# A graph network kernel: VectorE's path loop written as straight code with two register sets

## The edit

The loop over 8 paths a turn (`Fori`, with copies of the loaded registers, an add held over from one turn to the next, and a cleared product tile that feeds the first held-over add) becomes 64 paths of straight code for each group. There are two sets of 24 registers. Set 0 is loaded ahead of a group; after path 2, 10, 18, ... of a group the other set is loaded for the next eight paths. The coefficient's column is now a constant, and the three segment numbers of a path are copied just ahead of its product.

```diff
-            segs = [dve.alloc_register(f"seg{k}") for k in range(3 * U)]
-            held_to = dve.alloc_register("held_to")
-            GROUP_STEPS = 2 * NPATH + 2
-            COPY_TURNS = 4
+            segs = [[dve.alloc_register(f"seg{h}_{r}") for r in range(3 * U)] for h in range(2)]
+            at = {}
+            GROUP_STEPS = 2 * NPATH
             for g in range(NG):
                 k = g % 2
-                dve.load(segs, path_i[:, 0:3 * U])
-
-                dve.memset(prod[(U - 1) % 4], 0.0).then_inc(S["path_step"], 1)
-                dve.reg_mov(held_to, 0)
+                dve.load(segs[0], path_i[:, 0:3 * U])
                 dve.wait_ge(group_loaded[k], 2 * GT * 16 * (g // 2 + 1))
...
-                with dve.Fori(0, NPATH // U) as q:
...
-                    steps = q * (2 * U) + (GROUP_STEPS * g + 1)
-                    copy_segments(0, 3)
-                    product(0)
-                    add(U - 1, dve.snap(held_to, min_val=0, max_val=(SEGS - 1) * EXT), steps)
-                    for j in range(1, U):
-                        if j <= COPY_TURNS:
-                            copy_segments(3 + (3 * U - 3) * (j - 1) // COPY_TURNS, 3 + (3 * U - 3) * j // COPY_TURNS)
-                        product(j)
-                        add(j - 1, at[3 * j - 1], steps + 2 * j)
-                        if j == COPY_TURNS:
-                            dve.reg_mov(held_to, segs[3 * U - 1])
-                            dve.load(segs, path_i[:, bass.ds(q * (3 * U) + 3 * U, 3 * U)])
-                add(U - 1, dve.snap(held_to, min_val=0, max_val=(SEGS - 1) * EXT), GROUP_STEPS * (g + 1) - 1)
+                def product(n):
+                    src, edge, at[n] = (dve.snap(segs[n // U % 2][3 * (n % U) + r], min_val=0, max_val=(SEGS - 1) * EXT)
+                                        for r in range(3))
+                    dve.scalar_tensor_tensor(
+                        prod[n % 4].rearrange("p (t s) -> p t s", s=EXT), part(x_src[k], src),
+                        coef[:, n:n + 1], part(x_edge[k], edge), ALU.mult, ALU.mult).then_inc(S["path_step"], 1)
+
+                def add(n):
+
+                    to = part(msg[k], at[n])
+                    dve.wait_ge(S["path_step"], GROUP_STEPS * g + (2 * n + 1))
+                    dve.tensor_tensor(to, to, prod[n % 4].rearrange("p (t s) -> p t s", s=EXT), ALU.add
                                       ).then_inc(S["path_step"], 1)
+                for n in range(NPATH):
+                    product(n)
+                    if n:
+                        add(n - 1)
+                    if n % U == 2 and n + U < NPATH:
+                        turn = n // U + 1
+                        dve.load(segs[turn % 2], path_i[:, turn * (3 * U):(turn + 1) * (3 * U)])
+                add(NPATH - 1)
```

More of the change, by code:

```diff
@@ L956, in _ @@
                     dve.wait_ge(S["group_zeroed"], g)
[L958 to L962, removed]
-                                      ).then_inc(S["path_step"], 1)
-                with dve.Fori(0, NPATH // U) as q:
[L966 to L976, removed]
-                    steps = q * (2 * U) + (GROUP_STEPS * g + 1)
-                    copy_segments(0, 3)
-                    product(0)
-                    add(U - 1, dve.snap(held_to, min_val=0, max_val=(SEGS - 1) * EXT), steps)
-                    for j in range(1, U):
-                        if j <= COPY_TURNS:
-                            copy_segments(3 + (3 * U - 3) * (j - 1) // COPY_TURNS, 3 + (3 * U - 3) * j // COPY_TURNS)
-                        product(j)
-                        add(j - 1, at[3 * j - 1], steps + 2 * j)
-                        if j == COPY_TURNS:
-                            dve.reg_mov(held_to, segs[3 * U - 1])
-                            dve.load(segs, path_i[:, bass.ds(q * (3 * U) + 3 * U, 3 * U)])
```

## The computation

```
x1 = x_nodes[src].reshape(-1, 16, 32)
x2 = x_edges.reshape(-1, 16, 32)
i1, i2, i3 = path_indices[:, 0], path_indices[:, 1], path_indices[:, 2]
contrib = path_coeffs[None, :, None] * x1[:, i1, :] * x2[:, i2, :]
edge_out = zeros(...).at[:, i3, :].add(contrib)
L0 = zeros((n_nodes, 512)).at[dst].add(edge_out.reshape(-1, 512))
x = layernorm(x + L0)
# second layer: h = segment_sum(x[src], dst), or x for nodes without edges
# h = batchnorm(relu(h @ W.T + b)) * gamma + beta
x = layernorm(x + L1)
```

## The kernel as it stood

| what | value |
|---|---|
| time, median of 3 (lowest to highest) | 998.66 us (994.85 to 1005.83) |
| span of the profiled execution | 999.7 us |
| VectorE busy | 750.5 us (75%) |
| L973, the products: busy, mean | 145.0 us, 566 ns, x256 |
| idle before L973, releaser "issue" | 45.0 us |
| L962, the adds: busy, mean | 131.5 us, 506 ns, x260 |

### One profiled run, no edit

One profiled execution on the slowest core, in us unless ns is written; L12 is line 12 of the kernel. 1 busy time (PEld: TensorE's weight loads), 2 busy tenths in 40 slices (PEclk: granted clock), 3 DMA queues, 4 the chain that ended last, 5 costly groups with the idle time before them and its releaser, 6 DMA issues.

```text
span 999.7 us, 14034 instructions
## 1 busy us (share of the span) xinstructions
PE 652.7 (65%) x2374; PEld 410.2 (41%) x2374; DVE 750.5 (75%) x1646; ACT 408.7 (41%) x919; POOL 485.4 (49%) x424
## 2 busy tenths in 40 slices
PE   0000472062070076887888888988599989999998
PEld 0000251051060065666666666766455543333332
DVE  6368887878878804988898988889477856777775
ACT  2000031042050054666666666666377723444444
POOL 5879127437330022656556555556555471444440
PEclk9999997576576596999998998899799999999999
DMA  4673028247251064666666666665488856888885
GB/s 179 192 196 105 0 85 242 83 127 231 63 163 47 0 219 152 225 214 213 211 229 200 212 229 208 210 214 185 140 258 276 264 184 222 275 269 277 275 269 195
DMA packets 94693, 188.34 MB, mean 188 GB/s; under 512 B 16586, under 2 KB 16792, under 8 KB 94286
## 3 DMA queue, kind: packets, MB, share of 16 engines
q1 hardware_dynamic: 69326, 129.97, 38.1%
q0 software_dynamic: 25344, 58.14, 21.0%
HBM read 129.12 MB, written 83.72 MB: 213 GB/s over the span
## 4 chain that ended last, share of the span: by engine, by line
PE 25%; issue 24%; DMA 22%; DVE 12%; DVEq 9%; POOL 4%; ACT 3%; SPq 2%; ACTq 0%; POOLq 0%
DMA ring<-sum,node_row 8%; DMA ring<-in_x 7%; DVE arena L973 4%; POOL arena L423 3%; DMA ring<-z_d,cols_i 3%; DVE arena L962 3%; DVEq L970 3%; PE p_t L692 2%; PE p_sum L692 2%; DMA ring<-x_d 2%; DVEq L973 2%; DVE stat L1010 2%; PE p_t L664 2%; PE p_z L692 2%; PE p_sum L664 2%
## 5 line engine op out<-in xcount | busy, mean ns | idle before, releaser
L973 DVE SCALAR_TENSOR_TENSOR arena<-arena 128x320 f32 x256 | 145.0, 566 | 66.7 <-issue 45.0
L423 POOL DMA_INDIRECT ring<-sum,node_row x79 | 88.6, 1121 | 144.5 <-DMA ring<-in_x 120.3
L962 DVE TENSOR_TENSOR arena<-arena 128x320 f32 x260 | 131.5, 506 | 0.6
L612 PE MATMUL p_z<-W_hi,x_hi 128*128 128x512 f32 (+1 forms) x316 | 131.9, 417 | 0.0
L613 PE MATMUL p_z<-W_lo,x_hi 128*128 128x512 f32 (+1 forms) x316 | 131.4, 416 | 0.0
L423 POOL DMA_INDIRECT arena<-sum,node_row x79 | 78.7, 996 | 108.3 <-DVE arena L1125 90.4
L790 ACT ACTIVATE stdv<-mv,epsc 128x1 f32<-128x1 f32 (+1 forms) x158 | 46.4, 294 | 196.1 <-DVE mv L1014 196.1
L609 PE MATMUL p_z<-W_hi,x_lo 128*128 128x512 f32 (+1 forms) x316 | 96.2, 428 | 45.5 <-DVE x_lo L1033 45.0
L423 POOL DMA_INDIRECT ring<-in_x,cols_i x40 | 43.8, 1095 | 156.6 <-PE p_t L556 135.3
L487 POOL TENSOR_TENSOR acc<-acc,sq 128x512 f32<-128x512 f32 (+1 forms) x79 | 102.2, 1294 | 18.8 <-ACT sq L794 16.4
L1061 DVE SCALAR_TENSOR_TENSOR acc<-arena,noedge,acc 128x512 f32<-128x512 f32 (+1 forms) x79 | 95.1, 1203 | 11.4 <-DVE stat L1010 3.3
(11 more groups left out here) (176 smaller groups left out, 1478.6 us busy)
## 6 DMA issues: line engine op xcount, KB each, us to landing
ring<-in_x SPq DMA_DIRECT2D x78, 256.0 KB, 3.1
x_d<-ring SPq DMA_DIRECT2D x78, 256.0 KB, 2.9
z_d<-arena SPq DMA_DIRECT2D x78, 256.0 KB, 2.2
ring<-x_d SPq DMA_DIRECT2D x78, 256.0 KB, 3.4
sum<-ring SPq DMA_DIRECT2D x60, 256.0 KB, 3.9
out<-xT SPq DMA_DIRECT2D x26, 256.0 KB, 2.7
out<-WT SPq DMA_DIRECT2D x26, 256.0 KB, 2.7
out<-acc SPq DMA_DIRECT2D x26, 256.0 KB, 2.7
```

The costliest lines, as they stand in the source:

```text
L423: pool.indirect_dma_start(dest, None, table, bass.IndirectOffsetOnAxis(index[0:rows, at:at + 1], 0), **bounds).then_inc(done, 16)
L612: pe.matmul(p_z[k][0:rows, :], x1_hi[:, k, c, 0:rows], W_hi[:, c, :], start=False, stop=False)
L962: dve.tensor_tensor(to, to, prod[j % 4].rearrange("p (t s) -> p t s", s=EXT), ALU.add).then_inc(S["path_step"], 1)
L973: dve.scalar_tensor_tensor(prod[j % 4].rearrange("p (t s) -> p t s", s=EXT), part(x_src[k], at[3 * j]), coef[:, bass.ds(q * U + j, 1)], pa ...
```

## On the chip

The kernel now needs 0.89% less time.

| | before | after |
|---|---|---|
| time, median of 20 (lowest to highest) | 1002.64 us (994.85 to 1009.7) | 994.61 us (989.12 to 1003.45) |
| ratio, 95% interval | | 0.9911 [0.9886, 0.9935] |
| span of the profiled execution | 999.7 us | 997.0 us |
| first product to last path add | 56.80 to 349.47: 292.67 us | 57.38 to 341.79: 284.41 us |
| sequencer's loads of registers, in the groups + ahead of them | 32 + 4 | 28 + 4 |

The ratio is worth 8.9 us of 1002.64. The two profiled spans differ by 2.7 us only, one execution each, and executions of one kernel spread by more than that; the paths' stretch is what the two traces compare sharply, and it is 8.3 us shorter.

What follows compares the result with a forecast made beforehand. VectorE's paths were taken to bound the time from about 57 to 349 us. Savings of 2.2 us a group, 8.7 for four, about 8 as the first group waits, gave 990.7; forecast 991 us, 8 in 10 between 980 and 1001.

Steps and rivals of the forecast that it cites:

- four loads fewer: In VectorE's paths: one register load of eight in each group goes, 1.4 us a group; seven stay.
- turns of the loop: Between VectorE's products: a turn shows as 0.97 us instead of 0.87; eight turns go, 0.8 us a group.
- held-over adds: In VectorE's loop: one add held over from turn to turn goes for each group, 0.4 us.
- clearing, between groups: Ahead of each group's held-over add on VectorE: the clearing goes, 0.3 us a group.
- copies behind 28 loads: Behind each of seven loads a group, copies now ahead of the product cost about 0.1 us, 0.7 a group lost.
- Why two sets don't overlap the load: VectorE's sequencer stands in each load, in order; a second register set removes no such wait, seven of eight loads stay.
- the strongest way to slower: Straight code must be fetched: VectorE stalls 1.3 us once in 16 paths, 21 us, giving 1012 us; over 1% slower had 0.12.
- The whole of the gain reached the end: TensorE and ScalarE wait for each group's end, so what a group saves on VectorE comes off the end.

## Review

### Why the prediction was right, and which of its terms were not

**The main cause.** What VectorE waited for between its paths was the loading of segment numbers into registers, and straight code with two register sets leaves 28 of the 32 loads in place, each with its gap of 1.28 us. The loop looked like the culprit, as its gaps of 1.3 us came once a turn. With the 32 loads inside the groups left out, the loop took 959.53 us (ratio to before 0.9537): some 46 us lie in them. With its 28 left out the straight code took 960.12 us (0.9527), where with them it had 0.9911: some 38 us. The change took out 4 loads and some small work, and the kernel went from 1002.64 to 994.61 us, 0.9911 [0.9886, 0.9935]. The forecast of 991 us started from a median of 998.66 us for the kernel before, which twenty executions put at 1002.64; what it got right is the gain, 8 us forecast and 8.9 measured.

**The sum, term by term.** The paths' stretch became 8.3 us shorter. The gains, worked out from the two traces (a minus is a loss), in us for all four groups:

| term | forecast | measured |
|---|---|---|
| four loads fewer | 5.6 | 5.5 |
| turns of the loop | 3.2 | 1.8 |
| held-over adds | 1.6 | 1.6 |
| clearing, between groups | 1.2 | 1.2 |
| copies behind 28 loads | -2.8 | 0.6 |
| loads that took longer | none | -2.7 |
| fetching straight code | none in the sum | -0.7 |
| VectorE beside two long operations of GpSimd | none | 0.9 |

The measured column adds up to 8.2, and 0.1 us is in smaller things. So the total was right while two terms were off, the turns and the copies, and three were left out; that they offset each other is luck.

**Why two sets don't overlap the load: right.** The forecast read from the trace before that the product behind a load used registers copied earlier and still came only when the 1.6 us load was over, so that order alone holds it. With a single register set, loaded straight ahead of the path that reads it first, the kernel took 997.33 us, 0.9923 of before, and its paths 283.13 us against 284.41 us with two sets loaded five paths ahead. The gap is 1.28 us in both.

**One load fewer in each group, 1.4 us each: right.** From the product ahead of a load to the one behind it the loop took 2.25 us, 1.39 more than its usual 0.865. An eighth load put back in the straight code, and read, lengthened the paths from 284.41 us (283.79 in a second profile) to 289.37 us. That is 5.0 to 5.6 us for four, and the time's ratio to before rose to 0.9979.

**Held-over add, 0.4 us a group: right; turns of the loop, 0.8 us a group: too high by nearly half.** A group's second product came 0.87 us behind its first in the loop and comes 0.47 us behind it in straight code, 0.40 us for the add. The turns were priced by one row, 0.97 us between two products, and that row is of the second group. In the second and fourth groups every turn took 0.96 to 0.97 us, but in the first and third most took 0.89, as here in the third (the last row is the first product of a turn):

```profile
217.68 0.54 DVE L973 SCALAR_TENSOR_TENSOR arena<-arena 128x320 f32 x1
218.14 0.48 DVE L962 TENSOR_TENSOR arena<-arena 128x320 f32 x1
218.57 0.55 DVE L973 SCALAR_TENSOR_TENSOR arena<-arena 128x320 f32 x1
```

Against 0.865 us the turns inside the four groups sum to 1.8 us. The records of the sequencer show one register operation ahead of the first product of a turn that only two of the four groups have, 16 times from the second group's start to the fourth's end:

```profile
L973 DVEq ALU_OP  x16: 40/40/45, 137.7 to 340.3; - x16
```

The clearing and the rest of the hand-over gave 0.58 us from the second group's last add to the third's first product (3.35 us before, 2.77 after) and 0.3 us at the other two.

**Copies behind each load, put at 0.7 us a group lost: the cost is there, the loss isn't.** The forecast had the three copies of the next path delay its product by 0.1 us behind each load. They do: from the load's end to the next product it is 0.27 us in the loop and 0.36 to 0.37 us in straight code. But in straight code the load also starts earlier, 0.69 us ahead of the end of the add beside it instead of 0.57, and this the forecast left out. The gap is 1.28 us where the loop had 1.30. In the loop a register operation of 0.09 us stands just ahead of the load (at 141.52 us, the load at 141.65), and in straight code none; that this is the 0.12 us is likely, but no run left it out.

**Loads that took longer, left out of the forecast.** The third group saved only 1.46 us and the fourth 0.59. Part of this is the cheap turns of the third; the rest are early gaps that grew, in the fourth group to 2.10, 1.97 and 2.34 us, where the loop had 1.31, 1.97 and 1.37. Over all groups the gaps beyond their usual length went from 2.5 to 5.2 us, 2.7 us given back. In all but one of these gaps it is the load itself that is long, up to 2.66 us against a usual 1.60. It isn't that the DMA engines are busy. Here are stretches of the changed kernel from a load's start to its end (window and length in us, busy us of PE, PEld, DVE, ACT and POOL, then TensorE's clock, the share of the DMA engines, GB/s):

```profile
171.20:172.80 1.60, 0.00 (x0) 0.00 (x0) 0.70 (x2) 0.00 (x0) 1.29 (x2) 0.50 0.56 159
215.30:216.90 1.60, 1.11 (x5) 1.02 (x6) 0.66 (x2) 1.06 (x5) 1.32 (x1) 1.00 0.83 301
206.20:208.60 2.40, 2.40 (x11) 2.02 (x10) 0.68 (x2) 1.31 (x6) 0.80 (x2) 0.89 0.52 125
```

The first two loads took 1.60 us with the DMA engines 56% and 83% busy, the third 2.41 us with them 52% busy. What the 29 loads over 1.7 us have in common, in the five traces that have loads of 24 numbers inside the groups, is that each ran where the group before was being summed, and SyncE issued a store of summed rows while it ran; ten loads with such a store beside them stayed under 1.7 us, and no load without one was longer. Whether the store is the cause wasn't tried. Where a load falls against it is partly chance: a second profile of the same program has a gap of 1.64 us where the first has 2.27.

**Fetching straight code, the strongest way to slower, given 1012 us: didn't come.** Fetches rose from 18 to 27, yet in the straight code without loads a whole group of 64 paths ran with VectorE busy 55.67 of 55.90 us. The Trainium skill, "Runtime: NRT & Kernel Launch", section "Instruction fetch mechanics", has the sequencer fetch the next block while it runs the present one, mostly hidden; this trace agrees: in the changed kernel's paths seven products came 0.08 to 0.14 us late, each within 1.5 us ahead of a fetch on the queue, 0.7 us in all where 21 us were feared. One gap of 1.49 us at 121.23 us belongs here rather than to the loads: its load took 1.600 us, and a fetch stands at 119.9 us. The same section of the Trainium skill also says that a taken branch can force a fetch where its target isn't in the present window. Here a turn of the loop cost 0.03 or 0.10 us, and over the 32 turns, from 56.80 to 349.47 us, the queue brought code three times only.

**VectorE beside GpSimd, left out.** While GpSimd ran two long operations in the first group, an add and a product of VectorE took 6.26 and 5.74 us before; a product and an add took 5.40 and 5.74 us after. These 0.9 us are a part of the 2.97 us that the first group saved, and have nothing to do with loads or loop.

**The whole of the gain reached the end: right by the medians.** TensorE and ScalarE start on the last group when VectorE reports it, ScalarE's wait ending at 349.72 us before and at 342.05 after, and the ratio is worth 8.9 us for 8.3 us of paths. The two profiled executions alone don't show it: from the last path add to the end they took 650.3 us before and 655.2 after, and a second one of the changed kernel 651.6. Its limit showed with the loads left out: the straight code then reached the third group before GpSimd had cleared that group's sums, and waited 6.74 us.

### What to carry to other kernels

Before a loop is unrolled for its gaps, see in the sequencer's own records which instruction stands in the gap; if it is a register load, unrolling and double sets leave it. Loads left out took the gaps away, and a load of fewer numbers leaves a shorter one. Numbers known when the program is built should need no load; no run here tried that. Price a load by a load of its own size. Price a turn of the loop in every group, not by one row. When two sums of idle time are compared, see that they hold the same waits.

### What the runs showed that was not expected

- A load of 24 numbers took 1.603 us and one of 12 took 0.848, 63 ns for each number more. The line through these two points doesn't hold further down: it gives 0.16 us for a single number, and one took 0.555 us. 60 loads of 12 made the paths 3.1 us shorter than 28 of 24 (281.28 against 284.41 us), though they bring 720 numbers instead of 672. Of this 2.3 us are between the groups, where the load ahead of a group brings 12 numbers too (1.47, 2.01 and 1.46 us instead of 2.22, 2.77 and 2.21); inside the groups the two are nearly equal. The Trainium skill's "Runtime: NRT & Kernel Launch", section "Instruction fetch mechanics", has about 200 ns a register for the register loads that the runtime puts in; these are the kernel's own, from SBUF, at 63 ns, and for them the measurement decides.
- A load whose registers nothing reads isn't in the compiled program: 28 loads in the trace where the source asked for 32, and 994.64 us, as without the edit.
- Where GpSimd ran its two 128x3160 operations (91.14 to 102.29 us before), two instructions of VectorE took 12.0 us instead of 1.0, and 11.1 us after the change.
